# The last of eight one-hot vectors of a pick moved from DVE to ACT, for the first two pairs of tiles

### What does this kernel compute?

```python
e = jnp.stack([tbl_0[ids[:, 0]], ..., tbl_25[ids[:, 25]]], axis=1)     # 2048 x 26 x 128, float32
combined = jnp.concatenate([dense[:, None, :], e], axis=1)             # 27 features
interactions = jnp.einsum('bfd,bgd->bfg', combined, combined)
z = interactions[:, iu, ju]                                            # upper triangle, 351 products
h = jnp.concatenate([z, dense], axis=1)
h = jnp.maximum(h @ W_top1 + b_top1, 0.0)                              # 479 -> 512
h = jnp.maximum(h @ W_top2 + b_top2, 0.0)                              # 512 -> 256
y = h @ W_top3                                                         # 256 -> 1
```

### Which lines change?

For pairs 0 and 1 DVE makes seven of the eight vectors. ACT makes the eighth in two steps: the distance |id - row| as Abs of the ids with a bias of minus the row's number, then Relu(1 - distance), which is 1 where they are equal and 0 elsewhere. The distance is computed before ACT waits for the pick before; the vector after that wait, ahead of the move of that pick out of PSUM. PE waits for it before its last two products. POOL makes the negative row numbers once.

```diff
--- before.py
+++ after.py
@@ -50,6 +50,11 @@
 OH_HALVES = [(0, -(-OH // 2)), (-(-OH // 2), OH)]
 
 
+def last_onehot_by_act(v):
+
+    return v < EARLY
+
+
 def extras(v):
 
     return EXTRA_OF[v] if v < EARLY else 0
@@ -207,6 +212,9 @@
         row_id = sb("row_id", [P, VC])
         ids_b = sb("ids_b", [P, OH, CW], I32)
         onehot = sb("onehot", [P, VC, CW], F32R)
+
+        minus_row_id = sb("minus_row_id", [P, 1])
+        distance = sb("distance", [P, CW])
         xt = sb("xt", [P, 2, CW, NF])
         dn = sb("dn", [P, DN, CW])
         zs = sb("zs", [P, 2, NF, Q])
@@ -254,6 +262,9 @@
         ident_ready = sem("ident_ready")
         ones_ready = sem("ones_ready")
         row_id_ready = sem("row_id_ready")
+        minus_row_id_ready = sem("minus_row_id_ready")
+        distance_ready = sem("distance_ready")
+        last_onehot_made = sem("last_onehot_made")
         raw_loaded = [sem(f"raw_loaded{i}") for i in range(OH + EXTRA)]
         high_ready = sem("high_ready")
         low_ready = sem("low_ready")
@@ -375,6 +386,8 @@
         def _(pool):
             nc.gpsimd.iota(row_id[:], pattern=[[1, VC]], base=0, channel_multiplier=VC,
                            allow_small_or_imprecise_dtypes=True).then_inc(row_id_ready, 1)
+            nc.gpsimd.iota(minus_row_id[:], pattern=[[-1, 1]], base=1 - VC, channel_multiplier=-VC,
+                           allow_small_or_imprecise_dtypes=True).then_inc(minus_row_id_ready, 1)
             nc.gpsimd.memset(ident[:], 0.0).then_inc(ident_zeroed, 1)
             nc.gpsimd.memset(ones[:], 1.0).then_inc(ones_ready, 1)
             pool.wait_ge(ident_zeroed, 1)
@@ -412,6 +425,8 @@
                 for c in range(VC):
                     if c % HALF == 0:
                         pe.wait_ge(onehot_made, 2 * pn + c // HALF + 1)
+                    if c == VC - 1 and last_onehot_by_act(v):
+                        pe.wait_ge(last_onehot_made, pn + 1)
                     for part in (1, 0):
                         mm = nc.tensor.matmul(ps_t[:, n % 2, 0:CW], tables[k][part][:, c * D:(c + 1) * D], onehot[0:VP, c, :],
                                               start=(c == 0 and part == 1), stop=(c == VC - 1 and part == 0))
@@ -538,10 +553,39 @@
                 nc.scalar.copy(xt[:, v % 2].rearrange("p (tq s) f -> p s tq f", s=S)[:, :, :, 0],
                                dn[:, v % DN, :].rearrange("p (s tq) -> p s tq", s=S)).then_inc(dense_moved, 1)
 
+            def look_for_last_rows(v, k):
+
+                pn = pick_place["pick", v, k]
+                if k < OH:
+                    act.wait_ge(ids_b_loaded[0 if k < OH_HALVES[0][1] else 1], (v + 1) * 16)
+                    ids_k = ids_b[0:VP, k, :]
+                else:
+                    act.wait_ge(ids_extra_loaded, 16 * EARLY)
+                    ids_k = ids_extra[v][0:VP, (k - OH) * CW:(k - OH + 1) * CW]
+                if pn:
+                    act.wait_ge(last_onehot_made, pn)
+                else:
+                    act.wait_ge(minus_row_id_ready, 1)
+                    act.wait_ge(ones_ready, 1)
+                nc.scalar.activation(distance[0:VP], ids_k, ACT.Abs, bias=minus_row_id[0:VP]).then_inc(distance_ready, 1)
+
+            def make_last_onehot(v, k):
+
+                pn = pick_place["pick", v, k]
+                act.wait_ge(distance_ready, pn + 1)
+                nc.scalar.activation(onehot[0:VP, VC - 1, :], distance[0:VP], ACT.Relu, bias=ones[0:VP], scale=-1.0)\
+                    .then_inc(last_onehot_made, 1)
+
             def move_pick(v, k):
 
                 n = place["pick", v, k]
+                pn = pick_place["pick", v, k] + 1
+                ahead = pn < len(picks) and last_onehot_by_act(picks[pn][1])
+                if ahead:
+                    look_for_last_rows(*picks[pn][1:])
                 act.wait_ge(tp_ready, n + 1)
+                if ahead:
+                    make_last_onehot(*picks[pn][1:])
                 feature = NX + k if k < OH else NX - 1 - (k - OH)
                 nc.scalar.copy(xt[:, v % 2, :, feature], ps_t[:, n % 2, 0:CW]).then_inc(tp_moved, 1)
                 for h, (_, end) in enumerate(OH_HALVES):
@@ -618,6 +662,9 @@
             serve = {"table": round_table, "dense": move_dense, "pick": move_pick, "turn": move_turn, "dots": move_dots,
                      "load_dense": load_dense, "w1": move_w1, "mlp1": move_mlp1, "mlp2": move_mlp2, "mlp3": move_mlp3}
             for work in program:
+                if work == picks[0]:
+                    look_for_last_rows(*work[1:])
+                    make_last_onehot(*work[1:])
                 if work[0] in serve and not (work[0] == "dots" and work[2] % 2):
                     serve[work[0]](*work[1:])
                 if work == ("dots", NP - 1, STEPS - 1):
@@ -634,7 +681,7 @@
                 else:
                     dve.wait_ge(ids_extra_loaded, 16 * EARLY)
                     ids_k = ids_extra[v][0:VP, (k - OH) * CW:(k - OH + 1) * CW]
-                for c in range(VC):
+                for c in range(VC - 1 if last_onehot_by_act(v) else VC):
 
                     if c == 0 and pn:
                         dve.wait_ge(onehot_used, pn)
@@ -643,7 +690,7 @@
                         dve.wait_ge(tp_ready, place[w] + 1)
                     last = nc.vector.tensor_scalar(onehot[0:VP, c, :], ids_k,
                                                    row_id[0:VP, c:c + 1], None, ALU.is_equal)
-                    if c % HALF == HALF - 1:
+                    if c in (HALF - 1, VC - 2 if last_onehot_by_act(v) else VC - 1):
                         last.then_inc(onehot_made, 1)
 
             def split_table(k):
```

### What did one profiled run look like?

One profiled execution on the slowest core, in us unless ns is written; L12 is line 12 of the kernel. 1 busy time (PEld: TensorE's weight loads), 2 busy tenths in 40 slices (PEclk: granted clock), 3 DMA queues, 4 the chain that ended last, 5 costly groups with the idle time before them and its releaser, 6 DMA issues.

```text
span 372.8 us, 13639 instructions
## 1 busy us (share of the span) xinstructions
PE 333.3 (89%) x5904; PEld 302.9 (81%) x5904; DVE 252.1 (68%) x735; ACT 144.2 (39%) x259; POOL 247.7 (66%) x266
## 2 busy tenths in 40 slices
PE   0567778998899999999999999999999999999996
PEld 0556567997798998899988998899889988899884
DVE  1899998788779458865779368845867276922320
ACT  2345443444343443433443334333443434333232
POOL 3777776677777777777777767777677777770100
PEclk9999999999899999999999999999999999999999
DMA  7999642454536235442626245532653264423500
GB/s 232 287 281 268 187 120 68 137 142 109 148 89 161 69 105 139 87 146 74 173 78 169 70 129 120 138 79 77 162 165 73 73 169 101 94 64 70 88 17 2
DMA packets 67797, 46.23 MB, mean 124 GB/s; under 512 B 52159, under 2 KB 59343, under 8 KB 67738
## 3 DMA queue, kind: packets, MB, share of 16 engines
q1 hardware_dynamic: 54156, 16.05, 19.9%
q0 software_dynamic: 8272, 16.85, 16.6%
q10 hardware_dynamic: 5310, 12.45, 10.2%
HBM read 39.58 MB, written 5.76 MB: 122 GB/s over the span
## 4 chain that ended last, share of the span: by engine, by line
PE 79%; DVE 10%; issue 5%; ACT 2%; DMA 2%; ACTq 1%; DVEq 0%
PE ps_t L416 39%; PE ps_m L476 12%; PE ps_g L455 12%; DVE onehot L644 8%; PE ps_m L489 7%; PE ps_t L430 7%; DMA ids_b<-in_ids_rows 2%; PE ps_g L450 2%; ACT xt L546 1%; PE ps_m L497 1%; ACTq L582 1%; DVE table_lo L652 1%; ACT w_hi L587 0%; ACT h L601 0%; ACT table_hi L530 0%
## 5 line engine op out<-in xcount | busy, mean ns | idle before, releaser
L391 POOL DMA_INDIRECT x<-in_tbl,idx x256 | 245.7, 960 | 87.4 <-issue 73.1
L644 DVE TENSOR_SCALAR onehot<-ids_b,row_id 125x256 fp32r<-125x256 int32 x608 | 191.6, 384 | 80.0 <-PE ps_t L416 72.6
L416 PE MATMUL ps_t<-onehot,table_lo 125*128 125x256 f32 x608 | 158.1, 298 | 28.6 <-DVE table_lo L652 13.2
L416 PE MATMUL ps_t<-onehot,table_hi 125*128 125x256 f32 x608 | 148.9, 282 | 0.0
L416 PEld LDWEIGHTS ps_t<-onehot,table_lo 125*128 125x128 f32 x608 | 115.6, 190 | 38.7 <-issue 19.9
L416 PEld LDWEIGHTS ps_t<-onehot,table_hi 125*128 125x128 f32 x608 | 116.1, 191 | 0.2
L546 ACT COPY xt<-ps_t 128x256 f32<-128x256 f32 x80 | 54.4, 679 | 135.0 <-PE ps_t L416 135.0
L455 PEld LDWEIGHTS ps_g<-xt 128*27 128x27 f32 x3584 | 41.0, 105 | 16.4 <-issue 14.7
L455 PE MATMUL ps_g<-xt 128*27 128x27 f32 x3584 | 50.2, 193 | 3.7 <-issue 2.3
L557 ACT COPY xt<-ps_t 128x512 f32<-128x512 f32 (+1 forms) x68 | 48.4, 711 | 1.1 <-PE ps_t L430 1.1
L430 PE MATMUL ps_t<-ident,x 128*128 128x128 f32 x256 | 39.8, 275 | 0.0
(11 more groups left out here) (50 smaller groups left out, 197.3 us busy)
## 6 DMA issues: line engine op xcount, KB each, us to landing
ids_b<-in_ids_rows ACTq DMA_DIRECT2D x16, 640.0 KB
arrived<-in_tbl SPq DMA_DIRECT2D x12, 448.0 KB
z_scratch<-zs SPq DMA_DIRECT2D x56, 87.8 KB
x<-in_tbl,idx POOLq DMA_INDIRECT x256
arrived<-z_scratch SPq DMA_DIRECT2D x32, 58.5 KB
dn<-in_dense_cols ACTq DMA_DIRECT2D x8, 128.0 KB, 2.3
arrived<-z_scratch SPq DMA_DIRECT2D x15, 52.0 KB
arrived<-in_w_pairs SPq DMA_DIRECT2D x1, 702.0 KB
```

What stands on the lines that cost most here:

```text
L391: pool.indirect_dma_start(x[:, n % XR, i, :], None, table, bass.IndirectOffsetOnAxis(ap=idx[:, v * TPP + tl, f:f + 1], axis=0))\
L416: mm = nc.tensor.matmul(ps_t[:, n % 2, 0:CW], tables[k][part][:, c * D:(c + 1) * D], onehot[0:VP, c, :], start=(c == 0 and part == 1), sto ...
L644: last = nc.vector.tensor_scalar(onehot[0:VP, c, :], ids_k, row_id[0:VP, c:c + 1], None, ALU.is_equal)
```

### What were the times without the change?

| | before |
|---|---|
| median of 3 runs | 373.97 us (373.83 to 376.12) |
| the profiled execution | 374.57 us, span 372.8 us |
| PE busy | 333.3 us (89%) |
| DVE busy | 252.1 us (68%) |
| ACT busy | 144.2 us (39%) |
| POOL busy | 247.7 us (66%) |
| one-hot vectors (L644) | 608, 191.6 us, 384 ns mean |

### Faster or slower?

Run time went up by 1.6%.

The changed kernel takes 381.69 us (median; 377.64 to 382.28) against 374.14 us (373.57 to 376.99) of the kernel before, timed beside it: the ratio is 1.0162, with a 95% interval of 1.0117 to 1.0207. The change made the kernel slower by 1.6%. (The ratio is estimated from the single runs; that of the two medians alone would be 1.020.)

The account below looks back on a forecast made before the run. The prediction took DVE as the limit in pair 0 and PE later: 3.0 us saved, less 0.3 us at pair 1's start, 2.7, with PE's earlier second half 2.8 us, giving 371.2 us (369.9 to 373.3).

Parts of the forecast that it names:

- Which engine sets the pace of pair 0: Pair 0, 19.5 to 57 us: DVE sets the pace, busy 37.31 of 37.50 us, while ACT is busy 17.86 us.
- The saving in pair 0: Pair 0, 19.5 to 53 us: nine DVE periods each lose one vector of 0.33 us, 3.0 us in all.
- ACT has room for its two operations: Pair 0: each new ACT operation takes at most 0.43 us; 0.85 us of slack before DVE's split just lasts.
- The strongest way to the slower side: Pairs 0 and 1: ACT operations over 0.43 us, rounding limiting, late moves holding PE's banks; 377 us; slower 0.06.
- PE "carries the shift to the end unless the gathers fall behind": After pair 1's start: PE, busy 252.60 of 263.00 us, is the limit and keeps the saving to the end.

### Why was the prediction wrong?

The prediction was 371.2 us, a gain of 0.75%, and the kernel got 1.6% slower. The main cause of the measured outcome is that a shorter period of DVE in pair 0 made its table splits collide with POOL's gathers. Each collision costs a gather 0.8 us or a little more, and there are ten of them: the gather that the kernel before issued at 56.96 us came at 64.99, 8.0 us late, and PE, which got to pair 1 earlier, ran out of gathered rows. With the split issued in four pieces and everything else of the change kept, the ratio to the kernel before went from 1.0162 to 0.995.

**Which engine sets the pace of pair 0: right.** The prediction said that DVE does, busy for 37.31 of 37.50 us.

**The saving in pair 0: it came, but only in part for the reason given.** The prediction took 0.33 us for each vector (2.63 us for eight) and about 3.0 us in all. DVE's period went from 3.75 to 3.34 us, which is 0.41 us. The vector itself is 0.26 us of that, what one takes in which no gather ends; the 0.33 us was a mean that held the vectors lengthened by a gather. The other 0.15 us came because splits and gathers no longer started together: the split holds DVE for 1.13 us (40.93 to 42.06) and not 1.19 (44.46 to 45.65), the vector behind it for 0.26 us and not 0.32, and small differences make up the rest. So a part of the saving came from the same shift that made the loss, which the prediction did not foresee. The move of the second pick of pair 1 came at 58.72 us and not at 63.06, 4.3 us earlier; 0.2 us of this lead was there before the first such period (moves at 19.21 and 19.43 us).

**ACT has room for its two operations, but with nothing to spare: right.** The prediction took 0.43 us as the bound for one operation and said that the 0.85 us between the end of the rounding and the split would just last. The Relu holds the engine for 0.41 us before the move starts, and the rounding ends as DVE wants it:

```profile
42.33 0.51 ACT L576 ACTIVATE onehot<-distance,ones 125x256 fp32r<-125x256 f32 x1 [1.04 <-PE ps_t L431]
42.74 0.65 ACT L590 COPY xt<-ps_t 128x256 f32<-128x256 f32 x1
43.16 1.08 ACT L545 CAST w_hi<-arrived 125x1024 fp32r<-125x1024 f32 x1
```

The rounding ends at 44.24 us and the split starts at 44.28, where the vector ahead of it would have let it start at 44.25: the last one before a split holds DVE for 0.47 us where it waits for nothing, and 0.50 here. The Trainium skill, page "ScalarE: Activation LUTs", section "Table sets: the hidden batching unit", counts relu, copy and abs among the functions that every table set holds; the row agrees, as copy follows Relu 0.41 us after its start.

**The strongest way to the slower side: not the main cause.** The prediction laid the risk on ACT's operations and on late moves, with 377 us. With those operations kept and a useless eighth vector given back to DVE, so that no gather was shut out from 20 us on, the kernel took 377.53 us against 375.24, a ratio of 1.0056; so they are a part of the loss. With the change made for pair 1 alone the kernel took 374.85 us against 375.24, a ratio of 1.0012 (0.9978 to 1.0046). And with the eighth vector simply left out and no work for ACT at all the kernel was 0.84% slower (interval 0.39% to 1.28%), although it did less.

**The step that failed: PE "carries the shift to the end unless the gathers fall behind".** From pair 1 on the prediction took PE as the limit, which hands what pair 0 saves on to the end. The condition on the gathers was named and then taken as met, at a cost of nothing. What came in its place were gathers 8.0 us late in pair 0 and two waits of PE for gathered rows, 3.0 and 3.2 us. POOL's row of the kernel before showed that the gathers have little to spare:

```profile
L391 POOL DMA_INDIRECT x<-in_tbl,idx x256 | 245.7, 960 | 87.4 <-issue 73.1
```

They are issued every 1.25 us, and of the 87.4 us of idle time in front of them 73.1 us are POOL's own issue. So only 14.3 us were waits, and 4.7 us of those stand ahead of the first gather. And the gathers were taken as independent of DVE, which they are not. The kernel before has one such collision already, 0.66 us into a split:

```profile
18.40 1.23 DVE L652 TENSOR_TENSOR table_lo<-arrived,table_hi 125x1024 fp32r<-125x1024 f32 x1 [0.26 <-ACT table_hi L530]
19.06 1.38 POOL L391 DMA_INDIRECT x<-in_tbl,idx  x1 [0.30 <-issue]
```

It also has both numbers of what follows: a period of 3.75 us on DVE, three times 1.25 us on POOL, and splits that start within 0.02 us of a gather. That DVE's period is an exact multiple of POOL's is hardly chance: with seven vectors it is 3.34 us, so one vector more, 0.26 us, would make 3.60 us. Of the 0.15 us up to 3.75 the split loses 0.06 to the gather that starts at the same moment, and the vector behind it 0.05. DVE was held in step by POOL, and in step no gather is shut out. With a useless eighth vector on DVE the step came back: splits at 40.73 and 44.48, gathers at 40.74 and 44.49, each 0.94 us.

The other half of the step, that PE carries the shift to the end, held only in part even where no gather was late enough to make PE wait. With the split in four pieces the moves are 2.6 us ahead of the kernel before at 63 us and 1.0 us ahead at 118 us and at the end. Between 57 and 120 us PE waits there for one-hot vectors for 5.2 us, and 2.5 us in the kernel before; why was not isolated.

The Trainium skill, page "SBUF — State Buffer", section "Who interferes with whom", says that a DVE instruction with two inputs in SBUF contends with a GpSimd instruction that reads SBUF, as both read through one shared port, and that the order of issue decides who waits. The split has two inputs in SBUF and the gather takes its indices from there. The traces agree that a small shift in the order decides: a gather that started 0.27 us after the split took 1.76 us, one that started 0.01 us after it took 0.94 us. The same section has a probe in which this kind of DVE instruction did not stall a DMA; here it did, by 0.8 us. They agree in part on the instruction: the one-hot vectors, with one such tile as input, made no gather longer, but a gather that ended in one made the vector longer, 0.47 us and not 0.26. Section "SBUF: two separate sides" of the same page has the one that starts first keep the port for its whole instruction; here the measurement differs where the two start together, since the split's record begins 0.01 us ahead, yet the gather was not held up and the split lost 0.06 us.

**From late gathers to the time.** The gather at 76.23 us is the one that the kernel before issued at 70.33, 5.9 us earlier. (The 8.0 us had shrunk to 5.9 because POOL in the kernel before waited 2.4 us at 64 to 66 us for a free buffer.) Its rows land 4.8 us after its start, at 81.00 us; PE waits from 78 us on. This piece of the chain of waits and its like ahead of the second wait:

```profile
76.23 4.77 DMA x<-in_tbl,idx
...
114.56 6.30 DMA x<-in_tbl,idx
```

The pick before the first wait is moved 3.2 us ahead of the kernel before (78.61 us and 81.77), the turn behind it 0.4 us ahead (81.79 and 82.20). The second wait ends at 121 us. The rows that end it land 6.3 us after their gather's start, and how much of that is owed to other transfers was not isolated:

```profile
120.97 0.71 PEld L445 LDWEIGHTS ps_t<-ident,x 128*128 128x128 f32 x4 [3.40 <-issue]
121.00 1.09 PE L445 MATMUL ps_t<-ident,x 128*128 128x128 f32 x4 [3.23 <-DMA x<-in_tbl,idx]
```

The four transposes then take 1.09 us and not 0.60, for PE's granted clock has fallen. The windows of the changed kernel show it:

```profile
117.60:120.40 2.80, 0.17 (x2) 0.00 (x0) 2.65 (x9) 0.66 (x1) 2.19 (x3) 1.00 0.69 167
120.60:127.10 6.50, 6.10 (x87) 5.74 (x88) 1.81 (x6) 0.88 (x2) 4.98 (x6) 0.50 0.34 77
127.50:130.00 2.50, 2.50 (x23) 2.50 (x23) 0.76 (x3) 0.55 (x2) 1.89 (x2) 1.00 0.20 52
```

PE does 0.17 us of work in the 2.8 us of the first, while it waits for the rows; the second has a granted clock of 0.50, which is 1.2 GHz, and the third 2.4 GHz again. In the kernel before, the clock is 1.00 in this stretch. A shorter stretch at the lower level is in both kernels (0.50 from 96.8 to 99.9 us after, 0.53 from 98.2 to 101 us before), so it explains no difference. Wait and clock together take the move of this turn to 3.9 us late, where the move ahead of it was level with the kernel before, and the next ones to 5.6 us late at 134.7 us. The Trainium skill, page "TensorE: Matmul & The Clock Gate", section "Part 1: The HAM clock gate (the 'warmup' mystery)", has an idle PE fall to half rate; the trace agrees at the second wait, with 0.50 right behind it, while behind the first wait the granted clock stayed at 1.00. The gathers stay 5.6 to 6.2 us late to the end (the last one starts at 339.2 us and not at 333.6), and 2 us more are lost after 265 us in steps that were not isolated.

**What stays open.** With the vector left out and no work for ACT the loss is 0.84%, with the whole change, timed at another time, 1.62%; their intervals (0.39 to 1.28, 1.17 to 2.07) overlap a little. With a useless eighth vector, ACT's work and gathers undisturbed from 20 us on, 0.56% were lost (0.2 to 0.91). So ACT's work costs 0.2 to 0.9% when DVE gives nothing back for it. Which wait that is was not found. It can't be the main cause, as the kernel with the same work and the split in pieces was faster than before.

### What carries over to other kernels?

Before making an engine faster, look for what runs in step with it: two engines whose periods in the timeline are an exact multiple of each other, and start together to 0.02 us, may be holding each other there, and a shorter period ends that. Where POOL issues indirect DMAs without a pause, look at the durations of the DMA instructions beside DVE's instructions with two SBUF inputs, and issue those in short pieces: with 256 columns in place of 1024 the gathers between 15 and 56 us lost 1.2 us and not 8.4, for 0.21 us more of DVE's time for each table. Count what an instruction takes on its own, too: a mean over eight vectors said 0.33 us here, and one that no gather disturbs takes 0.26. And a reserve that a prediction needs ("unless the gathers fall behind") has to be counted, here what POOL's idle time holds beyond its own issue.

### What did the runs show of the hardware?

- A DVE subtraction of two SBUF tiles (125 x 1024, 1.21 us) makes an indirect DMA on POOL that starts 0.27 us after it last 1.76 us and not 0.94. When the two start within 0.02 us of each other the gather keeps its 0.94 us, and the subtraction takes 1.27 us.
- Two loops of which neither waits for the other's semaphore run in step: 3.75 us of DVE to 3 x 1.25 us of POOL, in the kernel before, with the useless eighth vector, and with the change in pair 1 alone.
- In a run of one-hot vectors (the ids, int32, compared with a column of row numbers) the gathers took 0.94 to 0.95 us. A vector in which a gather ends holds DVE for 0.41 to 0.47 us in the kernel before, and for 0.26 us where none does.
